# A graph layer's work orders re-placed, and the few nodes' one-hots compared on GpSimd

### Which function is being tuned?

```python
# x: (8, 1024, 128) f32, adj: (8, 1024, 1024) of 0/1, W: (256, 128), b: (128,)
S = 25
h = jnp.maximum(_layernorm(x, axis=-1), 0.0)
mask = adj != 0
scores = jnp.where(mask, -jnp.arange(N), -inf)
vals, idx = jax.lax.top_k(scores, S)             # the first 25 neighbours of a node
valid = vals > -inf
feats = jnp.where(valid[..., None], h[idx], -inf)
agg = feats.max(axis=2)
degree = mask.sum(axis=-1)
agg = jnp.where((degree <= S)[..., None], jnp.maximum(agg, 0.0), agg)
out = x + jax.nn.relu(jnp.concatenate([h, agg], -1) @ W + b)
```

### Which lines change?

The four compares that make `chosen` move from VectorE to GpSimd, as a step ahead of the indirect load. The node numbers are made after the first tile of a stage and read at the end of VectorE's stage before. The flags' matmuls move from ahead of the last gather into its middle. On ScalarE the selection goes ahead of the turned h and the degree row, and in the first stages ranks go ahead of the normalisation. The first loads, the row loads and the numbering of the next group get other places.

```diff
--- before.py
+++ after.py
@@ -334,16 +334,17 @@
             load_rows(0)
             sp.dma_start(xs[:, 2:4, :, :], x_g[:, 2:4, :, :]).then_inc(x_in, 16)
             turn_adj(1)
+            wait_masks(sp, 1)
             load_adj(2)
             for k in range(G):
                 if 2 <= k < G - 2:
                     turn_adj(k + 2)
                 turn_chosen(k)
                 turn_few(k)
+                if k + 1 < G:
+                    load_rows(k + 1)
                 if k == 1:
                     load_adj(4)
-                if k + 1 < G:
-                    load_rows(k + 1)
                 if k < 2:
                     turn_adj(k + 2)
                     load_adj((3, 5)[k])
@@ -441,6 +442,14 @@
                 pool.wait_ge(counting, COUNT_OPS * g + 4)
                 g_.tensor_tensor(both[:], shared[:, 0, :], shared[:, 1, :], ALU.mult).then_inc(counting, 1)
 
+            def choose(g):
+
+                pool.wait_ge(place_done, g + 1)
+                wait(pool, chosen_in, 16 * g)
+                wait(pool, nodes_row, g)
+                for t in range(NT):
+                    g_.tensor_scalar(chosen[:, t, :], count_up[:], place[:, t:t + 1], None, ALU.is_equal).then_inc(chosen_done, 1)
+
             def load_few(g):
 
                 pool.wait_ge(nodes_done, g + 1)
@@ -478,6 +487,7 @@
             third_part(1)
             count_chunks(0)
             for k in range(G):
+                choose(k)
                 load_few(k)
                 if k == 0:
                     rest_of_h(2)
@@ -642,19 +652,19 @@
             for k in range(G):
                 if k == 0:
                     turned_h(0)
+                    is_long(1)
                     deviation(2)
+                    ranks(1, 0)
+                    ranks(1, 1)
                     normalise(2)
                     first_part(2)
-                    is_long(1)
-                    ranks(1, 0)
-                    ranks(1, 1)
                     ranks(1, 2)
                     few_zero_one(0)
                     ranks(1, 3)
                     few_ranks(0)
+                    select(0)
                     for t in range(NT):
                         zero_one(2, t)
-                    select(0)
                     continue
                 start_maxima(k)
                 if k == 1:
@@ -664,30 +674,32 @@
                     ranks(k + 1, 0)
                     if k > 1:
                         second_part(k + 1)
-                    ranks(k + 1, 1)
                 if 1 < k < G - 3:
                     zero_one(k + 3, 0)
                 if k + 1 < G:
+                    ranks(k + 1, 1)
+                few_zero_one(k)
+                if k + 1 < G:
                     ranks(k + 1, 2)
-                few_zero_one(k)
+                if k == 1:
+                    zero_one(3, 0)
                 if k + 2 < G:
                     deviation(k + 2)
                 if k + 1 < G:
                     ranks(k + 1, 3)
                 positive(k - 1)
                 if k == 1:
-                    zero_one(3, 0)
                     zero_one(3, 1)
                 elif k + 3 < G:
                     zero_one(k + 3, 1)
                 few_ranks(k)
-                turned_h(k)
                 if k == 1:
                     zero_one(3, 2)
                     zero_one(3, 3)
+                select(k)
+                turned_h(k)
                 if k + 2 < G:
                     is_long(k + 2)
-                select(k)
                 if k + 2 < G:
                     normalise(k + 2)
                     first_part(k + 2)
@@ -730,7 +742,7 @@
 
                 pe.wait_ge(tile_most, g + 1)
                 wait(pe, degree_read, g)
-                wait(pe, nodes_done, g if g in (1, 2) else g - 1)
+                wait(pe, nodes_done, g if g == 2 else g - 1)
                 nc.tensor.matmul(small[0:1, DEGREES:DEGREES + P], degree_most[:, 0:1], id_f[:], start=True, stop=True).then_inc(degree_row, 1)
 
             def row_of_flags(g):
@@ -740,7 +752,7 @@
                     pe.wait_ge(few_consts, FEW_CONSTS)
                 pe.wait_ge(counting, COUNT_OPS * (g + 1))
                 pe.wait_ge(long_done, g + 1)
-                pe.wait_ge(degree_read, min(g + 2, G) if g > 1 else g + 1)
+                pe.wait_ge(degree_read, min(g + 2, G) if g != 1 else 2)
                 wait(pe, nodes_done, g)
                 for c in range(2):
                     nc.tensor.matmul(small[:, FLAGS:FLAGS + NT], over[:, c, :], tile_of[:], start=(c == 0), stop=(c == 1))
@@ -844,6 +856,8 @@
 
                 pe.wait_ge(few_picked, LEVELS * k + (1 if n == 0 else LEVELS))
                 for q in range(NQ):
+                    if n == 1 and q == HQ and k + 1 < G:
+                        row_of_flags(k + 1)
                     to = got[(NQ + n) % 2][:, q // HQ, (q % HQ) * C:(q % HQ + 1) * C]
                     held = [(0, q)] if n == 0 else [(1, q), (2, (q + HALF) % NQ)]
                     for level, chunk in held:
@@ -933,7 +947,7 @@
 
             for k in range(G):
 
-                number_at = ((7, 7, 7, 7), (2, 3, 4, 5))[k] if k < 2 else (0, 1, 3, 4)
+                number_at = ((5, 6, 7, 7), (2, 3, 4, 5))[k] if k < 2 else (0, 2, 3, 4)
                 cut_at = number_at[0]
                 for i in range(TILES):
                     if i < NQ:
@@ -944,13 +958,14 @@
                         if i == 2:
                             turn_h(0)
                         if i == 3:
+                            row_of_degrees(1)
                             row_of_flags(0)
                         if i == 4:
                             row_of_places(0)
                         if i == 5:
                             row_of_nodes(0)
-                        if i == 6:
-                            row_of_degrees(1)
+                    if k == 1 and i == 0:
+                        row_of_nodes(1)
                     if i == cut_at and k + 1 < G:
                         cut(k + 1)
                     for n in range(HALF):
@@ -958,7 +973,7 @@
                             number(k + 1, PAIR * n)
                             number(k + 1, PAIR * n + 1)
                     if k > 0:
-                        if i == 1:
+                        if i == 0 and k > 1:
                             row_of_nodes(k)
                         if i == 1 and k == 1:
                             row_of_degrees(2)
@@ -974,8 +989,6 @@
                         number_few(k)
                     if i == TILES - 2:
                         gather_more(k)
-                        if k + 1 < G:
-                            row_of_flags(k + 1)
                     if i == TILES - 1 and k + 1 < G:
                         row_of_places(k + 1)
             finish_last(G - 1)
@@ -1054,16 +1067,11 @@
 
                 dve.wait_ge(places_row, g + 1)
                 dve.wait_ge(flags_done, g + 1)
+                wait(dve, chosen_done, NT * g)
                 v.tensor_tensor(place[:], small[:, PLACES:PLACES + NT], flagged[:, 0:NT], ALU.mult).then_inc(place_done, 1)
                 wait(dve, key_step, KEY_OPS * g)
                 v.tensor_scalar(shut_key[:], small[0:1, PLACES + NT:PLACES + NT + 1], float(P), float(NQ), ALU.is_gt, ALU.mult)
                 v.reduce_max(counts[:], small[0:1, COUNTS:COUNTS + NQ * NT].rearrange("o (q t) -> o q t", t=NT), AX.X).then_inc(places_read, 1)
-
-                dve.wait_ge(place_done, g + 1)
-                wait(dve, chosen_in, 16 * g)
-                wait(dve, nodes_row, g)
-                for t in range(NT):
-                    v.tensor_scalar(chosen[:, t, :], count_up[:], place[:, t:t + 1], None, ALU.is_equal).then_inc(chosen_done, 1)
 
             def nodes(g):
 
@@ -1183,51 +1191,55 @@
                     low_picks(0, half, level)
             for k in range(G):
 
-                cut_at = (7, 2, 0)[min(k, 2)]
+                cut_at = (5, 2, None)[min(k, 2)]
                 for i in range(NQ):
                     if k + i == 0:
                         first_maxima()
-                    if i > 0:
-                        maxima(k, i)
                     if k == 0:
                         if i == 3:
                             most_in_chunks(0)
                             flags(0)
+                        if i == 5:
+                            places(0)
+                        if i == 6:
+                            nodes(0)
+                    if i > 0:
+                        maxima(k, i)
+                    if k == 0:
+                        if i == 2:
+                            most_degree(1)
+                            moments_of_tiles(2)
+                            moments(2)
                         if i == 4:
-                            places(0)
-                            most_degree(1)
-                        if i == 5:
-                            nodes(0)
-                    else:
-                        if i == 0:
-                            low_picks(k, 1, 0)
```

(20 more changed lines are left out.)

### What does the profiler show before the change?

How to read it: one execution, slowest core, us unless ns; L and a number is a source line. 1 busy time by engine, 2 the same in 40 slices (tenths; PEclk the granted TensorE clock), 3 DMA queues, 4 the chain that set the end, 5 groups by cost and what they waited for, 6 DMA issues and landing times.

```text
span 478.2 us, 9118 instructions
## 1 busy us (share of the span) xinstructions
PE 378.7 (79%) x2828; PEld 218.4 (46%) x2828; DVE 330.7 (69%) x763; ACT 259.3 (54%) x460; POOL 170.4 (36%) x286
## 2 busy tenths in 40 slices
PE   0594578698989869898958889598989898989675
PEld 0031434545555544545435455254646464646343
DVE  1593267297878738787963777677878788868643
ACT  5645526745758456666555666564857574541120
POOL 3244331434343503535340443415253534343300
PEclk9996689599999979999997999989999999999977
DMA  8794495996969682877875397925949543030300
GB/s 256 239 236 128 73 282 141 293 228 186 180 194 180 205 159 62 252 135 233 155 227 106 78 241 138 270 48 125 259 100 271 127 87 95 10 91 12 99 2 22
DMA packets 122316, 74.40 MB, mean 156 GB/s; under 512 B 95377, under 2 KB 112018, under 8 KB 122258
## 3 DMA queue, kind: packets, MB, share of 16 engines
q1 hardware_dynamic: 119954, 65.29, 57.4%
q0 software_dynamic: 2304, 8.39, 6.3%
HBM read 46.27 MB, written 4.19 MB: 106 GB/s over the span
## 4 chain that ended last, share of the span: by engine, by line
DMA 27%; PE 26%; DVE 18%; issue 13%; ACT 7%; POOL 3%; DVEq 2%; ACTq 2%; SPq 1%; POOLq 0%
DMA few_i<-in_adj_dram,node_at 14%; PE got L851 11%; DMA few_mask<-few_a 8%; PE got L824 7%; DVE acc L1103 5%; ACT few_a L576 3%; DMA last_row<-rank 2%; DVE pick_low L1023 2%; DVE few_pick L1031 2%; DVE chosen L1066 2%; PE prefix L788 2%; PE prefix L725 2%; DMA adj_i<-in_adj_dram 2%; DVEq L1086 2%; PE prefix L880 1%
## 5 line engine op out<-in xcount | busy, mean ns | idle before, releaser
L824 PE MATMUL got<-pick_low,hpart 128*128 128x512 bf16 x768 | 188.2, 386 | 7.5 <-POOL hpart L413 4.7
L1103 DVE TENSOR_TENSOR acc<-acc,got 128x1024 f32<-128x1024 f32 x112 | 136.2, 1216 | 54.1 <-PE got L824 53.2
L824 PEld LDWEIGHTS got<-pick_low,hpart 128*128 128x128 bf16 x768 | 71.5, 99 | 95.8 <-POOL hpart L413 8.1
L520 ACT CAST rank<-prefix 128x1024 bf16<-128x1024 f32 x60 | 60.5, 1009 | 42.4 <-issue 28.0
L851 PE MATMUL got<-hpart,few_pick 128*128 128x128 bf16 x1152 | 79.0, 234 | 4.6 <-DVE few_pick L1031 3.0
L851 PEld LDWEIGHTS got<-hpart,few_pick 128*128 128x128 bf16 x1152 | 73.9, 106 | 10.2 <-issue 7.4
L507 ACT ACTIVATE adj_a<-adj_i 128x1024 bf16<-128x1024 uint32 x64 | 67.2, 1051 | 0.4 <-DMA adj_i<-in_adj_dram 0.4
L1129 DVE TENSOR_REDUCE few_max<-got 128x128 f32<-128x1024 f32 x32 | 39.0, 1219 | 34.9 <-PE got L851 34.9
L448 POOL DMA_INDIRECT few_i<-in_adj_dram,node_at x16 | 16.8, 1050 | 121.7 <-DVE node_at L1072 121.7
L725 PE MATMUL prefix<-maskT,tri_rank 128*128 128x512 bf16 x128 | 42.2, 410 | 15.9 <-issue 11.7
L1023 DVE TENSOR_SCALAR pick_low<-rank 128x2048 bf16<-128x2048 bf16 x64 | 44.4, 737 | 0.6 <-ACT rank L520 0.6
(11 more groups left out here) (127 smaller groups left out, 484.3 us busy)
## 6 DMA issues: line engine op xcount, KB each, us to landing
adj_i<-in_adj_dram SPq DMA_DIRECT2D x15, 2048.0 KB, 8.7
out_dram<-y SPq DMA_DIRECT2D x16, 256.0 KB, 9.0
xs<-in_x_dram SPq DMA_DIRECT2D x14, 256.0 KB, 8.8
adj_i<-in_adj_dram SPq DMA_DIRECT2D x4, 512.0 KB, 6.1
maskT<-adj_a SPq DMA_TRANSPOSE x64, 4.5
last_row<-rank SPq DMA_DIRECT2D x32, 4.0 KB, 1.9
xs<-in_x_dram SPq DMA_DIRECT2D x1, 512.0 KB, 4.5
chosenT<-chosen SPq DMA_TRANSPOSE x16, 4.0
```

The costliest lines, as they stand in the source:

```text
L520: nc.scalar.copy(rank[:, g % 2, PAIR * i:PAIR * (i + 1), :], prefix[:]).then_inc(rank_done, PAIR)
L824: made = nc.tensor.matmul(bank, hpart[:, (k // 2) % 2, chunk, part, :], pick[:, level, chunk, :], start=(first and part == 0), stop=(last ...
L1103: v.tensor_tensor(acc[:, k % 2, :, :], acc[:, k % 2, :, :], got[i % 2][:], ALU.max).then_inc(max_done, 1)
```

### How long did it take before?

| | |
|---|---|
| time, median of 3 runs | 478.35 us (477.23 to 479.19) |
| the profiled execution's time | 480.03 us, its span 478.2 us |
| granted TensorE clock, mean | 0.938 |
| TensorE matmul busy | 378.7 us (79%) |
| VectorE busy | 330.7 us (69%) |
| ScalarE busy | 259.3 us (54%) |
| GpSimd busy | 170.4 us (36%) |
| chain that ended last | DMA 27%, TensorE 26%, VectorE 18%, issue 13%, ScalarE 7%, GpSimd 3% |

### What did the forecast say?

The prediction took the chain of waits through the few nodes to bound the steady stages. Gains of 11, 9, 3 and 2 us sum to 25 us, 20 taken for overlap on TensorE: 458 us, range 445 to 474.

### What happened to the run time?

Faster: a run takes 1.5% less time than it did.

The changed kernel takes 471.5 us (median of 4 runs, 470.6 to 472.19) against 478.77 us before on the same chip: ratio 0.985, 95% interval 0.980 to 0.990. That is 1.5% faster, outside the noise but inside the 2% that count as the same time, which had a chance of 0.07; it is a third of the gain that was forecast, and it lies within the range.

A forecast was written before the change was run, and what follows sets the result against it.

The forecast's parts named there:

- The node numbers come 2 us earlier: Steady stages: asking after the first tile and reading before the join brings node numbers near 319.6, some 2 us earlier.
- Four compares on GpSimd take 2.2 us: Four added 128x128 compares on GpSimd: estimated 0.55 us each, 2.2 us in all, against 0.72 us on VectorE.
- TensorE's stall for them takes back half of the gain, which leaves 1 us a plain stage, 11 us in all: TensorE waits about 2 us for compares ahead of its second tile; 1 us gained in each of 11 plain stages.
- The selection begins 2 to 3 us earlier, 9 us in four stages: ScalarE, four stages with further picks: selection ahead of turned h and degree row begins 2 to 3 us earlier, gaining 9 us.
- 3 us at the start, 2 us in the second stage: Start: few nodes' cast behind earlier ranks, 3 us; second stage: row load ahead of an adjacency load, perhaps 2 us.
- The strongest way to the other side: GpSimd compares over 1.1 us or late; TensorE and VectorE stand, 2.5 us lost per stage, about 500 us; slower: 0.13.

### Why was the prediction partly right?

The direction was right, the size was not: 471.5 us measured, 458 us forecast.

The main cause of the measured outcome is one new place in ScalarE's order. In the stages that gather further picks, the selection now stands ahead of the turned h and the degree row; with that order alone put back, the kernel takes 494.67 us in place of 471.5 us. Two thirds of this gain were then spent in the plain stages, which went from 24.59 to 25.92 us each, 12.0 us in nine, and in the first stages, 3.2 us.

- **The node numbers come 2 us earlier.** Right: 3.30 us after the places in place of 5.18 us.
- **Four compares on GpSimd take 2.2 us.** Close: 2.57 us.
- **TensorE's stall for them takes back half of the gain, which leaves 1 us a plain stage, 11 us in all.** This step failed: the nine plain stages lost 12.0 us. TensorE stood 1.91 us, as said, and most of the standstill for the few rows was saved. But that was 1.5 us a stage by the forecast's own figure and 1.4 us in the plain stages, less than the stall, so on TensorE it left no gain. And a second cost was not in the sum. VectorE read the numbers ahead of its join (the maximum over the two halves of `acc`), waited 1.52 us for them, and then ran its low picks (the one-hots of the two lowest ranks) beside GpSimd's issue of the indirect load and the subtraction behind it, 2.77 us for two where they had taken 1.29 us. Its second maximum came 2.6 us later. In four of the nine stages TensorE then stood 0.99 us more; in the other five the clock fell to 0.50 behind the first standstill, and twelve matmuls took 4.42 us in place of 2.75 us. Over the nine, TensorE stood 3.13 us a stage in place of 2.61 us and was busy for 22.79 us in place of 21.97 us, which makes the 1.3 us that a stage lost.
  The loss was not the compares' alone: with them back on VectorE and all else kept, the kernel took 477.44 us, because TensorE then stood 2.5 to 3.0 us for the second maximum in eight of nine plain stages. In kernels that leave out the DMA transposes (plain copies in their place), the changed orders took 25.93 us a plain stage, as with them; with the question for the numbers, their read and ScalarE's cast of the few rows all later it took 23.70 us, and with the question early again 25.02 us. With the transposes kept, the three together were not measured.
- **The selection begins 2 to 3 us earlier, 9 us in four stages.** Right mechanism, too small: the three later stages gained 16.4 us and the end 6.7 us. Counted from the places of its stage the selection began 3 to 4 us earlier in the three; the standstill for it all but ended (18.4 us of waits before, 0.5 us after), and so did the lower clock behind it, which the sum had not counted.
- **3 us at the start, 2 us in the second stage.** Wrong. The first cast of the few rows started at 47.82 us, later than the 47.05 us of before. The first node numbers came 2.3 us later (38.4 against 36.1 us), but the load had landed by 43.4 us: ScalarE came late, with a normalisation and a pair of ranks ahead of the cast. The second stage gained 5.0 us, but the third lost 7.1 us; its first numbering waited 3.63 us for masks that were still being transposed, and the rest of that loss was not traced.
- **The strongest way to the other side** had the right mechanism, both engines standing for the compares, but needed compares of 1.1 us each; they took 0.65 us.

### What carries over to other kernels?

When a chain is shortened, list every wait that the new order adds on the engine that is busiest, and price each as the standstill plus what runs slowly behind it; here waits of 1.4 us in the mean were saved and paid for with 1.91 us and then 0.99 us, or with slow matmuls. When taking one such wait away makes the kernel slower, do not conclude that it was free: look where the standstill went, and take the next one away as well. An instruction that waits for a load should not stand in a queue ahead of work that another engine needs: with the numbers asked for and read later, ScalarE's cast waited 3.65 us for its load, and TensorE stood 3.02 us for the ranks behind it.

### What did the runs show of the hardware?

- The fall of TensorE's clock is not certain after a short standstill. Behind 1.91 us it came in 5 of 9 plain stages of the changed kernel and in 3 of 9 of the kernel with plain copies that reads and casts later; behind the 0.7 to 1.9 us of the kernel before, in none. With the compares back on VectorE it did not come behind standstills of 2.7 and 2.9 us in two stages. What decides it was not settled. The Trainium skill, "TensorE: Matmul & The Clock Gate", Part 1, says that the array's clock is gated to 1.2 GHz when TensorE has been idle and is 2.4 GHz when it is kept busy; the granted clocks of 0.50 and 1.00 here agree.
- A low pick of 128x2048 bf16 on VectorE took 0.68 us alone, and as much inside GpSimd's issue of the indirect load, which took 1.26 us in place of 1.04 us. It took up to 2.18 us where GpSimd's subtraction on a 128x512 tile (1.17 us) began during it. In two stages the same pair went the other way: the pick took 0.90 us and the subtraction 1.48 us. A 1x1 operation of GpSimd that started during a long pick took 0.70 us in place of 0.23 us. With the read of the numbers behind the picks, all were quick again. The Trainium skill, "SBUF — State Buffer", section "Who interferes with whom", says that the two engines share one pair of ports and that one of them blocks for a whole instruction; the trace agrees in kind, as now one and now the other was late.
- The same 128x128 compare took 0.235 us on VectorE and 0.633 us (medians) on GpSimd. The Trainium skill, "GPSIMD Engine Reference", section 4.1, calls operations with one input roughly line-rate on GpSimd; for this small tile the measurement, 2.7 times as long, decides.
